# Convolution taps of the last two chunks: two groups of their own, folded taps for three groups, the head's y on VectorE

## The chip, the cores and the metric

The program runs on the 8 NeuronCores of one Trainium2 chip. Each core takes 4 of the 32 sequences and all of the weights; the cores do not wait for each other. The time is the device time of the slowest core, in microseconds (us). A core has five engines that run side by side and meet at semaphores: TensorE (PE in the profile, its weight loads as PEld), VectorE (DVE), ScalarE (ACT), GpSimd (POOL) and SyncE (SP), which here starts the transfers.

## The reference, cut to what matters

Four layers with residuals act on `x` of shape (32 sequences, 256 steps, 256 features):

```python
x = x + rnn(x, cond)              # h = tanh(x_t Wx + h Wh), 256 steps in a row
x = x + spikes(x, cond)           # u = a(u - s) + (1-a)(x_t W + s V); s = u > 1
x = x + moe(x, cond)              # 2 shared experts, 8 routed ones with the gates of the top 2
x = x + ssm(x, cond)

def ssm(x, conv_w, conv_b, Wp, Ws, A, dt, Wo):       # conv_w is cond: K = 32 taps per feature
    conv = conv_b + sum(x_pad[:, k:k + L] * conv_w[k] for k in range(K))
    proj = conv @ Wp + bp                            # 64 columns for b_t, 64 for c_t
    b_t, c_t, u = softplus(proj[..., :64]), tanh(proj[..., 64:]), x @ Ws + bs
    state = decay * state + dt * b_t * u             # one step after the other
    return (c_t * state) @ Wo + bo
```

The change concerns the last layer: its 32 convolution taps, and the step `y = c_t * state`.

## The kernel before

A core holds its 1024 tokens (256 steps of 4 sequences) with the features on the partitions, in two halves of 128 (`kd`). The two recurrences run step by step, one *slot* `g` of the main loop per step. The MoE follows behind them in 9 *chunks* of tokens: 64, seven times 128, and 64. In the text they are chunk 0 to chunk 8, so chunk 7 has 128 tokens and chunk 8 the last 64. After the recurrences (slot 265) the remaining MoE work, all of the end of chunk 7 and most of chunk 8, is dealt out at three parts to a slot. A part is one half of a product: `hidden_part` multiplies a chunk by an expert's first weights into one of three banks (`hid_bank`), and `output_part` multiplies the split hidden values (`hid_hi`, `hid_lo`) by the second weights into `y_bank`. The chain for one expert is: TensorE product, ScalarE activation (L834, L838), VectorE or GpSimd product with the other half or the gate (L1086, L1101, L1230), ScalarE upper half (L846), VectorE lower half (L1106), TensorE output. When a chunk's twelve experts are summed, VectorE adds the sum to the stream (L1115, `x3_done`, "X3" below).

The convolution of the last layer goes over *groups* of chunks (`GROUPS`). For each group the 32 taps are shared out: VectorE multiplies and adds its *own* taps in a bank (`tap`, L1004 and L1006, two instructions per tap, one for each feature half), ScalarE and GpSimd do others as product and addition (L861 and L1241), GpSimd adds both results (`merge`, L1246), TensorE projects (`project`), ScalarE copies the projection out (L782 to L787). For the last group alone 11 taps are *folded*: earlier, ScalarE multiplied the projection by each tap (22 matrices `folded`, one per tap and feature half), and TensorE adds them straight into the projection's bank with 22 f32 matmuls (`fold_taps`, L675). In the profile a product in f32 counts as two MATMUL instructions.

All engines run hand-written programs in a fixed order: an instruction that waits holds up all that stands behind it on its engine. The order comes from tables of slots (`TAP_SLOTS`, `SUMMED_AT`, `PROJECT_AT`, `MOE_SLOTS`) worked out when the program is built. Group 4 is chunk 6 and is worked on in slots 268 to 301, beside the MoE of chunks 7 and 8. The last group is chunks 7 and 8 together, 192 tokens.

After the last X3 comes the tail. TensorE adds the folded taps and projects the last group. The *head* (the first 832 tokens, all groups but the last) takes softplus on ScalarE (`soften`), the drive on GpSimd (L1250, L1252), the scan on VectorE (L1016), y on GpSimd (L1254). The last 192 tokens (`LAST`) take the same steps on ScalarE and VectorE. Then TensorE multiplies y by the output weights chunk by chunk (`outputs`, L711), VectorE or ScalarE adds (`add_out`, `copy_out`), and four transfers store the result. `outputs(0)` waits for the head's y.

Of the kernel before, what the change touches and what calls it, by code (L numbers as in the profile page):

```python
# [172 lines left out]
GROUPS = [(0, 2), (2, 4), (4, 5), (5, 6), (6, 7), (7, 9)]  # L173
# [38 lines left out]
def bank_uses():  # L212

    order = []
    for g in range(SLOTS):
        order += [(kind, n, i // 2) for kind, n, i in moe_at(g) if kind == "hidden" and i % 2 == 0]
        order += [("post", q, 0) for q, at in enumerate(PROJECT_AT) if at == g]
    return order
# [41 lines left out]
for _q, _n in enumerate(SUMMED_TAPS):  # L260
    _at = max(X3_AT[GROUPS[_q][1] - (1 if _q < LAST_GROUP else 2)] + 2, SUMMED_AT[-1][-1] + 2 if SUMMED_AT else 0)
# [5 lines left out]
SLOTS = max(X3_AT[CHUNKS - 1], PROJECT_AT[-1] + 1, TAPS_END[-1], SUMMED_AT[-1][-1] + KD) + 1  # L267
# [37 lines left out]
def additions(q):  # L305

    return sum(n - 1 for n in SUMMED_TAPS[:q])
# [8 lines left out]
def build(nc: bass.Bass, x_t: bass.AP, logs_w: bass.AP, small_w: bass.AP, big_w: bass.AP, out_t: bass.AP, gates_dram: bass.AP):  # L316
    with ExitStack() as ctx:
# [99 lines left out]
        ps_last = view(hid_bank[0], 2 * P)  # L417
        out_banks = [view(b, P) for b in (*rnn_bank, spike_bank, y_bank, *hid_bank[1:], dve_bank)]
# [49 lines left out]
        def bank_of_post(q):  # L468
            return BANK_USES.index(("post", q, 0)) % HID_BANKS
# [17 lines left out]
        HEAD, LAST = slice(0, group(LAST_GROUP).start), group(LAST_GROUP)  # L487
# [9 lines left out]
        SCAN_AFTER = 4  # L497
# [58 lines left out]
        def _(pe):  # L556
# [111 lines left out]
            def fold_taps():  # L668

                pe.wait_ge(folds_done, FOLDED)  # L670
                for f in range(FOLDED):
                    k, kd = divmod(TAP_OPS - FOLDED + f, KD)
                    at = group(LAST_GROUP).start + k * B
                    n = group_size(LAST_GROUP)
                    nc.tensor.matmul(ps_last[:, 0, 0:n], folded[:, f, :], stream[:, kd, at:at + n], start=f == 0, stop=False, skip_group_check=True)  # L675

            def project(q):

                n = group_size(q)
                post = ps_post[bank_of_post(q)] if q < LAST_GROUP else ps_last  # L680
                skip_products = [(skip[:, k, :], stream[:, k, in_stream(group(q))]) for k in range(KD)]
                if q == LAST_GROUP:
                    products(post[0:N_STATE, 1, 0:n], skip_products, first=False)
                    pe.wait_ge(product_added, KD * additions(q + 1))
                    products(post[:, 0, 0:n], [(proj[:, k, :], tap_sum[q % 2][:, k, 0:n]) for k in range(KD)], first=False)
                    pe.wait_ge(taps_done, sum(GROUP_TAPS))
                else:
# [30 lines left out]
            for g in range(SLOTS):  # L718
# [28 lines left out]
                if g in PROJECT_AT:  # L747
# [4 lines left out]
            pe.wait_ge(post_copied, POST_COPIES * LAST_GROUP)  # L752
            fold_taps()
            project(LAST_GROUP)
            for c in range(CHUNKS):
                if c in COPIED:
                    residual(c)
                outputs(c)

        @block.scalar  # L760
        def _(act):
# [40 lines left out]
            for g in range(SLOTS):  # L802
# [62 lines left out]
                if g - 1 in PROJECT_AT:  # L865
# [11 lines left out]

            z_copies(LAST_GROUP)
# [437 lines left out]
```

## Time and profile before

| | us |
|---|---|
| three runs | 382.8, 382.84, 386.6 (median 382.84) |
| the profiled execution | 382.95 |
| its span, core 5 (the slowest) | 380.8 |
| spans of the 8 cores | 377.1 to 380.8 |
| PE busy | 348.3 (91%) |
| DVE, ACT, POOL busy | 294.3 (77%), 261.1 (69%), 217.8 (57%) |

The span runs from a core's first instruction to its last one. The profiled execution took 2.15 us more than its span. The busy share is a mean over stages with different limits, so the stages are read one by one: a timeline row gives the start, the duration, the engine, the line of the kernel, the tile written and the tiles read, and the number of instructions merged in it; a bracket names how long the engine had been idle and who ended that. The granted clock is 1.00 at 2.4 GHz and 0.50 at 1.2 GHz.

### The profile page before, as it was taken

The numbers are of one execution on the slowest core, as the hardware profiler recorded it, in microseconds if no ns is written. First come the engines' busy times: TensorE is split into PE (matmuls) and PEld (weight loads), VectorE is DVE, ScalarE is ACT, GpSimd is POOL, SyncE is SP. The second block draws the span as 40 slices with busy tenths as digits, with TensorE's granted clock in tenths as the row PEclk, the third lists the DMA queues.
The fourth block names the chain that finished last, engine by engine and source line by source line (L and its number), as shares of the span: only waits on it lengthen the run. The fifth ranks groups of instructions, "written<-read, shape, count | busy, mean of one in ns | idle before, by whom it ended". The sixth has DMA issues, their size and how long they took to land.

```text
span 380.8 us, 22428 instructions; the slowest of 8 cores (377.1 to 380.8 us)
## 1 busy us (share of the span) xinstructions
PE 348.3 (91%) x8918; PEld 333.6 (88%) x8918; DVE 294.3 (77%) x1654; ACT 261.1 (69%) x1233; POOL 217.8 (57%) x412
## 2 busy tenths in 40 slices
PE   2589989899999999999999899999999998959896
PEld 2477978799999999999999899899999997959785
DVE  3666688768656799866577699998788989997884
ACT  3554687767667677776577777886877786864814
POOL 2765557832551266438734596577545765993750
PEclk9999999999999999999999999999999999987999
DMA  8994321002000200020002000010001001000003
GB/s 185 295 300 159 114 60 32 4 5 53 11 4 4 60 3 4 7 59 6 3 3 61 3 5 4 5 59 4 4 3 61 4 5 54 8 29 4 2 2 110
DMA packets 6871, 17.13 MB, mean 45 GB/s; under 512 B 1776, under 2 KB 3056, under 8 KB 6768
## 3 DMA queue, kind: packets, MB, share of 16 engines
q1 hardware_dynamic: 6688, 15.70, 14.1%
q8 instruction: 71, 1.16, 1.2%
q14 instruction: 32, 0.26, 0.3%
q10 hardware_dynamic: 80, 0.00, 0.0%
HBM read 14.62 MB, written 1.08 MB: 41 GB/s over the span
## 4 chain that ended last, share of the span: by engine, by line
PE 68%; DVE 20%; issue 4%; ACT 3%; DMA 3%; POOL 0%; SPq 0%; DVEq 0%; ACTq 0%; POOLq 0%
PE rnn_bank L562 21%; PE hid_bank L562 20%; PE spike_bank L562 14%; PE y_bank L562 13%; DVE dve_bank L1006 4%; DVE hid_lo L1106 3%; DMA rows<-big_w 2%; DVE u_mem L1043 2%; DVE w_split L1077 2%; DVE h_split L1052 1%; DVE spikes L1046 1%; DMA small<-small_w 1%; DVE minus_kept L1057 1%; ACT h_split L808 1%; ACT minus_kept L800 0%
## 5 line engine op out<-in xcount | busy, mean ns | idle before, releaser
L562 PE MATMUL rnn_bank<-h_split,wh_split 128*128 128x40 f16 (+3 forms) x3060 | 130.8, 182 | 13.4 <-DVE h_split L1052 5.7
L562 PEld LDWEIGHTS rnn_bank<-h_split,wh_split 128*128 128x128 f16 x3060 | 109.9, 98 | 22.4 <-DVE h_split L1052 9.6
L562 PE MATMUL hid_bank<-stream_split,w_split 128*128 128x128 f16 (+1 forms) x1728 | 120.3, 215 | 4.9 <-DVE act_g L1086 4.0
L562 PEld LDWEIGHTS hid_bank<-stream_split,w_split 128*128 128x128 f16 x1728 | 93.4, 99 | 5.2 <-DVE act_g L1086 4.2
L808 ACT ACTIVATE h_split<-rnn_bank 128x8 f16<-128x8 f32 x255 | 45.1, 177 | 71.6 <-PE rnn_bank L562 69.2
L562 PE MATMUL spike_bank<-spikes,v_split 128*128 128x40 f16 (+3 forms) x2040 | 91.7, 180 | 1.0 <-DVE spikes L1046 0.9
L562 PE MATMUL y_bank<-hid_hi,w_split 128*128 128x128 f16 (+1 forms) x864 | 91.0, 215 | 1.2 <-DVE hid_lo L1106 0.8
L1043 DVE TENSOR_TENSOR u_mem<-spike_bank,minus_kept 128x8 f32<-128x8 f32 x256 | 41.7, 163 | 61.7 <-PE spike_bank L562 56.7
L1241 POOL TENSOR_TENSOR tap_sum<-tap_sum,tap_product 128x128 f32<-128x128 f32 (+2 forms) x114 | 65.3, 582 | 27.7 <-ACT tap_product L861 27.3
L1230 POOL TENSOR_TENSOR hid<-hid,gates_all 128x256 f32<-128x256 f32 (+1 forms) x72 | 58.1, 809 | 38.1 <-ACT hid L838 23.9
L562 PE MATMUL y_bank<-hid_lo,w_split 128*128 128x128 f16 (+1 forms) x432 | 75.0, 215 | 0.0
L1006 DVE SCALAR_TENSOR_TENSOR dve_bank<-stream,small,dve_bank 128x128 f32<-128x128 f32 (+2 forms) x212 | 73.4, 387 | 0.0
L562 PEld LDWEIGHTS spike_bank<-spikes,v_split 128*128 128x128 f16 x2040 | 70.5, 97 | 1.8 <-DVE spikes L1046 1.7
L562 PEld LDWEIGHTS y_bank<-hid_hi,w_split 128*128 128x128 f16 x864 | 66.4, 98 | 2.0 <-DVE hid_lo L1106 1.3
L800 ACT ACTIVATE minus_kept<-u_mem,minus_a 128x4 f32<-128x4 f32 x242 | 58.3, 291 | 14.0 <-DVE u_mem L1043 12.8
L1106 DVE TENSOR_TENSOR hid_lo<-hid,hid_hi 128x256 f16<-128x256 f32 (+1 forms) x108 | 52.2, 484 | 0.9 <-ACT hid_hi L846 0.8
L861 ACT ACTIVATE tap_product<-stream,small 128x128 f32<-128x128 f32 (+2 forms) x114 | 48.7, 434 | 0.1
L846 ACT ACTIVATE hid_hi<-hid 128x256 f16<-128x256 f32 (+1 forms) x108 | 41.9, 390 | 6.3 <-POOL hid L1230 3.4
L1052 DVE TENSOR_TENSOR h_split<-rnn_bank,h_split 128x8 f16<-128x8 f32 x255 | 39.6, 155 | 5.8 <-ACT rnn_bank L809 5.8
L809 ACT ACTIVATE rnn_bank<-rnn_bank 128x8 f32<-128x8 f32 x255 | 43.9, 172 | 0.0
L562 PEld LDWEIGHTS y_bank<-hid_lo,w_split 128*128 128x128 f16 x432 | 41.7, 98 | 0.0
L1046 DVE SCALAR_TENSOR_TENSOR spikes<-spike_bank,minus_kept 128x8 f16<-128x8 f32 x256 | 39.5, 154 | 0.0
(144 smaller groups left out, 454.8 us busy)
## 6 DMA issues: line engine op xcount, KB each, us to landing
rows<-big_w SPq DMA_DIRECT2D x14, 512.0 KB, 9.1
gates_all<-gates_scratch SPq DMA_DIRECT2D x7, 512.0 KB, 3.9
stream<-x_t SPq DMA_DIRECT2D x1, 896.0 KB, 14.0
small<-small_w SPq DMA_DIRECT2D x1, 772.0 KB, 8.6
small<-small_w SPq DMA_DIRECT2D x1, 571.0 KB, 11.3
gates_all<-gates_scratch SPq DMA_DIRECT2D x2, 256.0 KB, 3.5
out_t<-stream SPq DMA_DIRECT2D x2, 256.0 KB, 2.5
small<-small_w SPq DMA_DIRECT2D x1, 384.0 KB, 3.4
```

Of the source, the lines that this page charges most:

```text
L562: last = nc.tensor.matmul(out, w, v, start=first and j == 0, stop=j == len(pairs) - 1, skip_group_check=True)
L800: nc.scalar.activation(minus_kept[(s + 1) % 2][:, k, :], u_mem[:, k, :], ACT.Copy, scale=minus_a[:, k, 0:1]).then_inc(kept, 1)
L808: nc.scalar.activation(h_split[0][:, :, step(g + 1)], at, ACT.Tanh, scale=1.0 / W_SCALE).then_inc(h_hi_done, 1)
L809: nc.scalar.activation(h_exact_of(g + 1), at, ACT.Tanh, scale=1.0 / W_SCALE).then_inc(h_ready, 1)
L861: nc.scalar.activation(to[:, kd, 0:n], stream[:, kd, at:at + n], ACT.Copy, scale=taps[:, kd, k:k + 1]).then_inc(product_done, 1)
L1006: ins = nc.vector.scalar_tensor_tensor(out, window, taps[:, kd, k:k + 1], total, ALU.mult, ALU.add)
L1043: nc.vector.tensor_tensor(u_mem[:], sums, minus_kept[s % 2][:], ALU.subtract).then_inc(membrane, 1)
L1046: nc.vector.scalar_tensor_tensor(spikes[:, :, step(s)], sums, W_SCALE, minus_kept[s % 2][:], ALU.subtract, ALU.is_gt).then_inc(spiked, 1)
L1052: nc.vector.tensor_tensor(h_split[1][:, :, step(g + 1)], h_exact_of(g + 1), h_split[0][:, :, step(g + 1)], ALU.subtract).then_inc(h_lo_don ...
L1106: nc.vector.tensor_tensor(hid_lo[n % SPLITS][:, :, tokens], hid[n % HIDS][:, :, tokens], hid_hi[n % SPLITS][:, :, tokens], ALU.subtract).t ...
L1230: nc.gpsimd.tensor_tensor(hid[n % HIDS][:, :, tokens], hid[n % HIDS][:, :, tokens], gate, ALU.mult).then_inc(gated, 1)
L1241: nc.gpsimd.tensor_tensor(to, to, tap_product[a % 2][:, kd, 0:n], ALU.add).then_inc(product_added, 1)
```

## The change

The last two chunks become groups of their own: group 5 is chunk 7 (128 tokens), group 6 is chunk 8 (64 tokens). Groups 4, 5 and 6 now have the 11 folded taps on TensorE, each into a bank of its own (the two banks of the first recurrence and `hid_bank0`), which are free by then. In the slots of the main loop TensorE does one folded matmul at the end of each slot: 22 of group 4 from slot 268 on, 11 of group 5 from slot 296 on. The other 11 of group 5 and all 22 of group 6 stand after the last X3.

The shares of the 32 taps become (own on VectorE, product and addition on ScalarE and GpSimd, folded): group 4 was (21, 11, 0) and is (10, 11, 11); group 5 was (17, 4, 11) over 192 tokens and is (13, 8, 11) over 128; group 6 is (21, 0, 11) over 64. Group 5 has a merge on GpSimd now. The head still ends at token 832. Its scan stands behind all taps on VectorE, and its y follows there instead of on GpSimd. `add_out` of all chunks stands behind the y of the last 192 tokens. The banks of the outputs change with the banks of the projections.

```diff
-GROUPS = [(0, 2), (2, 4), (4, 5), (5, 6), (6, 7), (7, 9)]
+GROUPS = [(0, 2), (2, 4), (4, 5), (5, 6), (6, 7), (7, 8), (8, 9)]
-SUMMED_TAPS, SUMMED_EVERY = [13, 13, 11, 11, 11, 4], [2, 1, 1, 1, 1, 1]
+SUMMED_TAPS, SUMMED_EVERY = [13, 13, 11, 11, 11, 8, 0], [2, 1, 1, 1, 1, 1, 1]
-FIRST_SUMMED = [TAPS - n for n in SUMMED_TAPS[:-1]] + [EARLY_TAPS - SUMMED_TAPS[-1]]
+FOLDING = [LAST_GROUP - 2, LAST_GROUP - 1, LAST_GROUP]
+FIRST_SUMMED = [TAPS - n for n in SUMMED_TAPS[:-3]] + [TAPS - FOLDED // KD - n for n in SUMMED_TAPS[-3:-1]] + [EARLY_TAPS]
...
+FOLDS_FIRST = {q: X3_AT[GROUPS[q][1] - 1] + 1 for q in FOLDING[:2]}
+FOLDS_IN_SLOTS = {FOLDING[0]: FOLDED, FOLDING[1]: FOLDED // 2}
...
-        ps_last = view(hid_bank[0], 2 * P)
-        out_banks = [view(b, P) for b in (*rnn_bank, spike_bank, y_bank, *hid_bank[1:], dve_bank)]
+        ps_folding = {q: view(b, 2 * P) for q, b in zip(FOLDING, (*rnn_bank, hid_bank[0]))}
+        out_banks = [view(b, P) for b in (rnn_bank[0], spike_bank, y_bank, *hid_bank[1:], dve_bank, rnn_bank[1])]
...
+            def fold_tap(q, f):
+                k, kd = divmod(TAP_OPS - FOLDED + f, KD)
+                at = group(q).start + k * B
+                n = group_size(q)
+                nc.tensor.matmul(ps_folding[q][:, 0, 0:n], folded[:, f, :], stream[:, kd, at:at + n], start=f == 0, stop=False, skip_group_check=True)
...
+                for q, first in FOLDS_FIRST.items():
+                    if g == first:
+                        pe.wait_ge(folds_done, FOLDED)
+                        pe.wait_ge(x1_done, 2 * T // SPIKE_STEPS)
+                        pe.wait_ge(x3_done, GROUPS[q][1])
+                    if first <= g < first + FOLDS_IN_SLOTS[q]:
+                        fold_tap(q, g - first)
...
-            pe.wait_ge(post_copied, POST_COPIES * LAST_GROUP)
-            fold_taps()
+            pe.wait_ge(post_copied, POST_COPIES * (LAST_GROUP - 1))
+            for f in range(FOLDS_IN_SLOTS[LAST_GROUP - 1], FOLDED):
+                fold_tap(LAST_GROUP - 1, f)
+            for f in range(FOLDED):
+                fold_tap(LAST_GROUP, f)
+            project(LAST_GROUP - 1)
             project(LAST_GROUP)
             for c in range(CHUNKS):
                 if c in COPIED:
                     residual(c)
+                if c == OWN_BANK_OF_POST:
+                    pe.wait_ge(post_copied, POST_COPIES * LAST_GROUP + 3)
                 outputs(c)
...
             for i in range(OWN_EARLY, GROUP_TAPS[LAST_GROUP]):
-                if i == OWN_EARLY + SCAN_AFTER:
-                    scan(HEAD, 0)
                 tap(LAST_GROUP, i)
-            add_out(0)
-            add_out(2)
+            scan(HEAD, 0)
+            dve.wait_ge(scanned, 1)
+            nc.vector.tensor_tensor(by_time(y_t, HEAD), by_time(c_t, HEAD), turned(state, HEAD), ALU.mult).then_inc(head_read, 1)
...
             scan(LAST, 1)
-            add_out(4)
...
-            for c in range(6, CHUNKS):
+            for c in range(CHUNKS):
                 if c not in COPIED:
                     add_out(c)
...
-            pool.wait_ge(scanned, 1)
-            nc.gpsimd.tensor_tensor(by_time(y_t, HEAD), by_time(c_t, HEAD), turned(state, HEAD), ALU.mult).then_inc(head_read, 1)
```

How the instructions stand now is shown at three places. The first is TensorE in the MoE, where the first expert of chunk 8 begins (the row of 128x64 products into `hid_bank`). Before:

```order
L562 MATMUL y_bank<-hid_lo,w_split 128x128
L562 MATMUL y_bank<-hid_hi,w_split 128x128
L562 MATMUL hid_bank<-stream_split,w_split 128x64 x24
L562 MATMUL y_bank<-hid_hi,w_split 128x128
L562 MATMUL y_bank<-hid_lo,w_split 128x128
```

And of the change:

```order
L571 MATMUL y_bank<-hid_lo,w_split 128x128
L571 MATMUL y_bank<-hid_hi,w_split 128x128
L681 MATMUL rnn_bank<-stream,folded 128x128
L571 MATMUL hid_bank<-stream_split,w_split 128x64 x18
L681 MATMUL rnn_bank<-stream,folded 128x128
L571 MATMUL hid_bank<-stream_split,w_split 128x64 x6
L571 MATMUL y_bank<-hid_hi,w_split 128x128
```

One f32 matmul of 128 columns stands at the end of each slot, among the f16 products of the experts. The list has 33 such rows ahead of the last X3.

The second place is VectorE from the last X3 on (first row). Before:

```order
L1115 SCALAR_TENSOR_TENSOR stream<-y_bank,stream 128x2x64
L1006 SCALAR_TENSOR_TENSOR dve_bank<-stream,small,dve_bank 128x192 x18
L1016 SCALAR_TENSOR_TENSOR rows<-decay_run,rows 64x832
L1006 SCALAR_TENSOR_TENSOR dve_bank<-stream,small,dve_bank 128x192 x4
L1006 SCALAR_TENSOR_TENSOR conv<-stream,small,dve_bank 128x192 x2
L1030 SCALAR_TENSOR_TENSOR stream<-rnn_bank,small,stream 128x64 x2
L1030 SCALAR_TENSOR_TENSOR stream<-spike_bank,small,stream 128x128 x2
L1126 TENSOR_TENSOR rows<-rows 64x192
```

And of the change:

```order
L1137 SCALAR_TENSOR_TENSOR stream<-y_bank,stream 128x2x64
L1028 SCALAR_TENSOR_TENSOR dve_bank<-stream,small,dve_bank 128x128 x8
L1028 SCALAR_TENSOR_TENSOR conv<-stream,small,dve_bank 128x128 x2
L1026 TENSOR_SCALAR dve_bank<-stream,small 128x64 x2
L1028 SCALAR_TENSOR_TENSOR dve_bank<-stream,small,dve_bank 128x64 x38
L1028 SCALAR_TENSOR_TENSOR conv<-stream,small,dve_bank 128x64 x2
L1038 SCALAR_TENSOR_TENSOR rows<-decay_run,rows 64x832
L1143 TENSOR_TENSOR rows<-rows 64x832
L1146 TENSOR_TENSOR rows<-rows 64x192
```

24 instructions of 192 columns with the scan between them have become 10 of 128 and 42 of 64 columns, the scan (64x832) behind them all, and the head's y after it. The adds of the outputs (`stream<-...`) are no longer ahead of the last 192 tokens' steps.

The third place is TensorE from the last X3 on. Before:

```order
L675 MATMUL hid_bank<-stream,folded 128x192 x22
L562 MATMUL hid_bank<-stream,small 64x192 x2
L562 MATMUL hid_bank<-tap_sum,small 128x192 x2
L562 MATMUL hid_bank<-conv,small 128x192 x2
L562 MATMUL rnn_bank<-rows,w_out_dt 128x64 x2
```

And of the change:

```order
L681 MATMUL rnn_bank<-stream,folded 128x128 x11
L681 MATMUL hid_bank<-stream,folded 128x64 x22
L571 MATMUL rnn_bank<-conv,small 128x128 x2
L571 MATMUL rnn_bank<-stream,small 64x128 x2
L571 MATMUL hid_bank<-stream,small 64x64 x2
L571 MATMUL hid_bank<-conv,small 128x64 x2
L571 MATMUL rnn_bank<-rows,w_out_dt 128x64 x2
```

The folded taps are narrower and more, there are two projections, and the first product of the outputs (last row) still follows them.

## Rows read from the trace of the kernel before

**Rows 1.** All cores: span, mean granted TensorE clock.

```profile
core 4: 380.4 us, clock 0.994
core 5: 380.8 us, clock 0.991
```

**Rows 2.** Core 5, stretches: PE, PEld, DVE, ACT, POOL busy (instructions), clock, DMA.

```profile
330.00:335.00 5.00, 5.00 (x81) 4.71 (x81) 4.82 (x16) 4.63 (x16) 5.00 (x9) 1.00 0.02 5
335.00:340.00 5.00, 2.18 (x57) 2.06 (x54) 5.00 (x17) 3.47 (x12) 5.00 (x9) 1.00 0.15 53
```

**Rows 3.** Timeline of PE, core 5, from the MoE of chunk 8 on.

```profile
336.67 0.51 PE L562 MATMUL hid_bank<-stream_split,w_split 128*128 128x64 f16 x12
341.23 0.82 PE L562 MATMUL hid_bank<-stream_split,w_split 128*128 128x64 f16 x12 [4.04 <-DVE act_g L1086]
...
354.07 0.65 PE L562 MATMUL hid_bank<-stream,small 128*64 128x128 f32 x4
354.66 0.20 PE L562 MATMUL y_bank<-hid_hi,w_split 128*128 128x64 f16 x1
...
358.47 0.47 PE L562 MATMUL y_bank<-hid_hi,w_split 128*128 128x64 f16 x2
...
359.65 7.42 PE L675 MATMUL hid_bank<-stream,folded 128*128 128x192 f32 x44 [0.38 <-DVE stream L1115]
...
370.07 0.66 PE L562 MATMUL rnn_bank<-rows,w_out_dt 64*128 64x64 f32 x4
...
376.48 1.10 PE L562 MATMUL rnn_bank<-rows,w_out_dt 64*128 64x128 f32 x8
```

**Rows 4.** Waits of PE on core 4, 330 to 381 us: total, times, longest.

```profile
PE hid_bank L562 <- DVE act_g L1086: 2.5, 1, 2.5
PE y_bank L562 <- DVE hid_lo L1106: 0.8, 1, 0.8
```

**Rows 5.** Core 4, stretches of 1 us: PE busy (instructions), granted clock, DMA.

```profile
342.00:343.00 1.00, 1.00 (x18) 0.50 0.00 0
...
345.00:346.00 1.00, 1.00 (x22) 0.80 0.00 0
```

**Rows 6.** Timeline of DVE on core 4: the last X3.

```profile
358.75 0.29 DVE L1115 SCALAR_TENSOR_TENSOR stream<-y_bank,stream 128x128 f32<-128x128 f32 x1 [0.62 <-PE y_bank L562]
```

**Rows 7.** Timeline of DVE, core 5.

```profile
335.18 1.11 DVE L1006 SCALAR_TENSOR_TENSOR dve_bank<-stream,small,dve_bank 128x128 f32<-128x128 f32 x4
...
340.89 0.28 DVE L1086 SCALAR_TENSOR_TENSOR act_g<-act_t,hid_bank 128x128 f32<-128x128 f32 x1
...
359.30 0.29 DVE L1115 SCALAR_TENSOR_TENSOR stream<-y_bank,stream 128x128 f32<-128x128 f32 x1 [0.62 <-PE y_bank L562]
359.51 5.94 DVE L1006 SCALAR_TENSOR_TENSOR dve_bank<-stream,small,dve_bank 128x192 f32<-128x192 f32 x18
365.36 1.88 DVE L1016 TENSOR_TENSOR_SCAN rows<-decay_run,rows 64x832 f32<-64x832 f32 x1
...
377.62 0.47 DVE L1030 SCALAR_TENSOR_TENSOR stream<-rnn_bank,small,stream 128x64 f32<-128x64 f32 x2 [1.06 <-PE rnn_bank L562]
```

**Rows 8.** Groups of DVE, 323 to 381 us, core 5: busy us, mean ns.

```profile
L1133 DVE TENSOR_TENSOR rows<-rows 64x192 f32<-64x192 f32 x1 | 0.5, 475 | 0.0
L1126 DVE TENSOR_TENSOR rows<-rows 64x192 f32<-64x192 f32 x1 | 0.3, 340 | 0.0
```

**Rows 9.** Timeline of POOL, core 5.

```profile
339.28 2.98 POOL L1241 TENSOR_TENSOR tap_sum<-tap_sum,tap_product 128x128 f32<-128x128 f32 x6
...
356.82 0.51 POOL L1230 TENSOR_TENSOR hid<-hid,gates_all 128x128 f32<-128x128 f32 x1
...
362.98 1.96 POOL L1252 TENSOR_TENSOR rows<-rows 64x832 f32<-64x832 f32 x1
367.31 2.35 POOL L1254 TENSOR_TENSOR rows<-rows 64x832 f32<-64x832 f32 x1 [2.37 <-DVE rows L1016]
```

**Rows 10.** Timeline of ACT, core 5.

```profile
357.76 1.28 ACT L870 ACT_TABLE_LOAD   x1
```

More of the change, by code:

```diff
@@ L216, in bank_uses @@
         order += [(kind, n, i // 2) for kind, n, i in moe_at(g) if kind == "hidden" and i % 2 == 0]
-        order += [("post", q, 0) for q, at in enumerate(PROJECT_AT) if at == g]
+        order += [("post", q, 0) for q, at in enumerate(PROJECT_AT) if at == g and q not in FOLDING]
     return order
@@ L260 @@
 for _q, _n in enumerate(SUMMED_TAPS):
+    if not _n:
+        SUMMED_AT.append([])
+        continue
     _at = max(X3_AT[GROUPS[_q][1] - (1 if _q < LAST_GROUP else 2)] + 2, SUMMED_AT[-1][-1] + 2 if SUMMED_AT else 0)
@@ L305, in additions @@
 def additions(q):
-    return sum(n - 1 for n in SUMMED_TAPS[:q])
+    return sum(n - 1 for n in SUMMED_TAPS[:q] if n)
 def wait(engine, sem, value):
@@ L484, in wait_bank @@
                 engine.wait_ge(evacuated, shared_before(n) + 1)
-        HEAD, LAST = slice(0, group(LAST_GROUP).start), group(LAST_GROUP)
+        HEAD, LAST = slice(0, group(LAST_GROUP - 1).start), slice(group(LAST_GROUP - 1).start, TOKENS)
         by_time = lambda ap, s: ap[:, s].rearrange("p (t b) -> p t b", b=B)
@@ L496, in build @@
         POST_COPIES = 4
-        SCAN_AFTER = 4
+        OWN_BANK_OF_POST = 6
         COPIED = range(1, CHUNKS, 2)
@@ L666, in route @@
                                      for k in range(KD) for a, b in PASSES], first=False).then_inc(router_sums, 1)
[L668 to L675, printed above, removed]
+            def fold_tap(q, f):
[3 more added lines that the diff above has]
+                nc.tensor.matmul(ps_folding[q][:, 0, 0:n], folded[:, f, :], stream[:, kd, at:at + n], start=f == 0, stop=False, skip_group_check=True)
             def project(q):
                 n = group_size(q)
-                post = ps_post[bank_of_post(q)] if q < LAST_GROUP else ps_last
+                post = post_of(q)
                 skip_products = [(skip[:, k, :], stream[:, k, in_stream(group(q))]) for k in range(KD)]
@@ L683, in project @@
                     products(post[0:N_STATE, 1, 0:n], skip_products, first=False)
-                    pe.wait_ge(product_added, KD * additions(q + 1))
-                    products(post[:, 0, 0:n], [(proj[:, k, :], tap_sum[q % 2][:, k, 0:n]) for k in range(KD)], first=False)
                     pe.wait_ge(taps_done, sum(GROUP_TAPS))
@@ L688, in project @@
                     pe.wait_ge(merged, q + 1)
-                    wait_bank(pe, BANK_USES.index(("post", q, 0)))
-                last = products(post[:, 0, 0:n], [(proj[:, k, :], conv[q % 2][:, k, 0:n]) for k in range(KD)], first=q < LAST_GROUP)
+                    if q not in FOLDING:
+                        wait_bank(pe, BANK_USES.index(("post", q, 0)))
+                last = products(post[:, 0, 0:n], [(proj[:, k, :], conv[q % 2][:, k, 0:n]) for k in range(KD)], first=q not in FOLDING)
                 if q < LAST_GROUP:
@@ L881, in _ @@
             nc.scalar.preload_act_table_set("gelu_and_others")
+            c_copy(LAST_GROUP - 1)
             c_copy(LAST_GROUP)
@@ L995, in tap @@
                 wait(dve, taps_done, done + i - KD + 1)
+                if i == GROUP_TAPS[q] - KD:
+                    wait(dve, post_sums, q - 1)
                 if k == 0:
@@ L999, in tap @@
                             dve.wait_ge(x3_done, GROUPS[q][1] - 1)
-                        wait(dve, post_sums, q - 1)
                         if q == 0:
```

20 lines of the change are left out of this document (11 added, 9 removed).

## The prediction

> **What bounds the kernel now.** I read the spans of all cores first, then busy time by stretches, then TensorE's timeline and waits, then the other engines around each wait.
>
> Core 5 is the slowest, core 4 is 0.4 us behind it [rows 1]. Up to about 335 us TensorE is the bound: it is busy 5.00 of 5.00 us at the full clock [rows 2]. In the next stretch it is busy 2.18 of 5 and VectorE 5.00. The timeline names the wait: TensorE ends a row at 337.18 (336.67 + 0.51) and has nothing to do for 4.04 us until VectorE's `act_g` [rows 3], which starts at 340.89 behind rows of group 4's taps [rows 7]. On core 4 the same wait is 2.5 us [rows 4]. Behind it the granted clock is 0.50: on core 4 for all of 342 to 345 and for 0.4 us of the next one, whose mean is 0.80 (0.6 at 1.00, 0.4 at 0.50) [rows 5]. That is 3.4 us at 1.2 GHz, in which 1.7 us of full-clock work is done, so 1.7 us are lost. After that TensorE is the bound again up to the last X3, but for a wait of 0.8 us on `hid_lo` [rows 4] and two gaps of about 0.25 us like the one in the row at 358.47, where two products take 0.47 and a lone one 0.20 [rows 3].
>
> The last X3 ends at 359.59 on core 5 [rows 7], at 359.04 on core 4 [rows 6]. Then VectorE is the bound: 18 taps, the scan, 6 more taps [rows 7]. GpSimd's y of the head ends at 369.66 (367.31 + 2.35) [rows 9], the outputs start at 370.07 [rows 3], which is X3 + 10.5, the last add ends at 378.09 [rows 7], 8.0 later, and the store takes the 2.7 to the span's end [rows 1]. X3 to end is 21.2 us.
>
> **The folded taps ahead of the last X3.** 33 folds, two f32 instructions each, go into a TensorE that is full. Price: two f32 products of 128 columns among f16 ones take 354.07 to 354.66 [rows 3], 0.295 each. 33 x 0.295 = 9.7 us. The row shows four instructions in a run, not a lone pair. The bounds: 22 folds of 192 columns take 7.42 [rows 3], 0.337 each; scaled by columns that is 0.225 (7.4 us in all), unscaled 0.34 (11.1 us). I take 0.295, since that row has this width and these neighbours. The weights of such a product stay 128 columns wide however few columns stream through.
>
> What these 9.7 us run into: 19 of them (slots 268 to 286) stand ahead of the place where TensorE now waits, 5.6 us. That is more than either wait, so the wait for `act_g` goes, 4.04 us on core 5 and 2.5 on core 4. VectorE loses 4 taps ahead of `act_g` (15 there were, 11 there are), 4 x 0.255 = 1.0 us, so it is no later than before; 0.255 is 1.11 less the 0.09 by which a row of taps overlaps the next one (359.51 + 5.94 against 365.36), over 4 [rows 7]. What is late next there is TensorE itself. With no wait, no drop of the clock: 1.7 us come back. The 0.8 and twice 0.25 us of gaps close as well, since TensorE now comes later to work whose ScalarE and GpSimd chain isn't moved: 1.3 us. The rest of group 4's taps that VectorE loses (18) lie where it waits for TensorE anyway: nothing.
>
> X3 on core 4: 359.04 + 9.7 - 2.5 - 1.7 - 1.3 = 363.2. On core 5, with 4.04 for 2.5 and at least the same for the clock: 362.3 at most. So core 4 becomes the slowest.
>
> **The tail.** VectorE has 10 taps of 128 columns at 0.255 = 2.6, and 42 of 64 columns. For 64 columns: an add of the outputs of that width, same kind of instruction with a bank read, takes 0.47 for two [rows 7], less 0.09 and halved 0.19; the step from 192 (5.85 / 18 = 0.325) to 128 (0.255), taken once more, gives 0.185. 42 x 0.19 = 8.0. Bounds: a third of 0.325, 0.11 (4.6), and 0.255 (10.7). The taps that were 24 x 0.325 = 7.8 are 10.6: splitting the group saves columns and pays more starts. The scan stays 1.88 [rows 7] but now comes after them all.
>
> The head's y moves from GpSimd (2.35, [rows 9]) to VectorE. Its like is L1133, 192 columns in 0.475, against 0.340 for the sum L1126 of the same size [rows 8]. L1133 reads the state turned, with a jump at every element. With one column a nanosecond in L1126 the fixed part is 0.14; the rest of L1133 scaled from 192 to 832 columns gives 1.6. Bounds: 1.0 at L1126's rate, 2.35 as on GpSimd.
>
> The Trainium skill (SBUF — State Buffer, section Door 1) says that consecutive accesses run at full rate only within a line of 16 bytes and pay at each new line. The trace agrees, 0.475 against 0.340; without that rule the y would be 1.0 and the total 0.6 lower.
>
> Outputs start at X3 + 0.1 + 2.6 + 8.0 + 1.9 + 1.6 + 0.2 of hand-overs = 14.4, where they started at 10.5: 3.9 us more.
>
> Beside it lies: GpSimd's ten additions behind its last gate (which ends at 357.33, 2.3 ahead of X3), 10 x 0.5 = 5.0 [rows 9], and a merge under 1: X3 + 3.7. ScalarE's seven products run alongside, then a table load of 1.28 [rows 10] and two passes like GpSimd's in size: under X3 + 6. GpSimd's two steps of the drive, 1.96 each [rows 9]: X3 + 10 at most, and the scan is due at 10.7. Without that cover every microsecond would count in full. TensorE's 11 folds and 22 narrow ones (the last row of [rows 3] has four products in 1.10, under 0.28 each), 9.3 at most, with the first projection X3 + 10.6, then the last projection behind the last tap at about 11.3. ScalarE's copies and a second table load let y of the last 192 tokens come at about X3 + 19.4; TensorE wants it at 14.4 + 5.8 + 0.6 = 20.8. Moving `add_out` to the end costs nothing while that holds.
>
> But TensorE now idles from about X3 + 11.3 to X3 + 14.4. After an idle time of 2.5 us the clock was 0.50 for 3.4 us [rows 4, 5]. The outputs are one chain of f32 products on TensorE, so I add the same 1.7 us.
>
> From the outputs' start on: 8.0 + 1.7 + 2.7. Tail: 14.4 + 12.4 = 26.8. The four stores come closer together than before; up to 1 us, taken as nothing and kept in the range.
>
> **Sum.** Core 4: 363.2 + 26.8 = 390.0. The profiled execution took 382.95, 2.15 more than its span [rows 1]: 392.1. The median of the runs shown is 382.84, 0.1 less. I forecast **392 us**, 2.4% slower. About 1% is what a measurement of this kernel can tell from no change.
>
> **Rivals.**
> *The folds hide* (not slower). If the f32 pairs slip between the f16 products at little cost, only the wait, the clock and the gaps count: X3 on core 4 is 353.5 + 33p with price p, the total 382.5 + 33p. It decides from p = 0.13 down, where the total is within 1% of before. At p = 0.085, two matmuls at the pace of the 12 in 0.51 [rows 3], it is 385. For it: ends of matmuls are modelled, so a full TensorE may have room. Against: the row of f32 products took 0.295 each in the same surroundings. Chance 0.11.
> *Cheap folds.* At 0.225, 2.3 us less: 390; with narrow taps at 0.11 as well, 3.4 less again: 386. Chance 0.17.
> *The clock holds in the tail.* TensorE's idle time is shorter, or split by the last projection: 390.4. Against it are the waits of 2.5 and 4.04 us, each followed by 0.50. Chance 0.15.
> *Dear folds or stores in a queue.* Folds at 0.34 add 1.5, the stores up to 1, y at GpSimd's pace 0.7: 395. Chance 0.10.
> My forecast keeps 0.47.
>
> **How the numbers follow.** The predicted time is the likeliest case, 392. The range takes in the cheap-fold case with its narrow taps and the dear case: 386 to 396; what hides more lies below. Faster by over 1% would need the folds and the tail's taps both near nothing: 0.02. Within 1%: the hiding case and the far end of cheap folds, 0.11. Slower by over 1%: 0.87.
>
> **What will show it.** In the profile after, the wait of TensorE on `act_g` is gone and no 0.50 stands around 342 to 346; each fold moves the next f16 product by about 0.3; the last X3 ends near 363 on the slowest core; 38 taps of 64 columns run in one row of about 7.3 us; the scan starts 10.7 behind X3; y takes 1.6; TensorE then idles about 3 us, and 0.50 shows in the outputs. I am wrong if a fold moves its neighbours by less than 0.13, if the wait on `act_g` stays, or if the narrow taps run at 0.11.

## The result: 396 us, and where the time went

The changed kernel took 396.0 us (median of four runs, 395.6 to 398.3), the kernel before in the same comparison 383.1. The ratio is 1.034, with a 95% interval of 1.031 to 1.038. The direction was forecast, the size was not: the forecast was 392, its range ended at 396. One execution in all the runs below (392.95 us, of the kernel with five folded taps) had a whole die at a lower clock, and its ratio leaves it out.

The profiled execution took 396.26 us; its slowest core is core 1. Span and clock of that core:

```profile
core 1: 394.5 us, clock 0.971
```

TensorE's waits on that core from 325 us on (total, times, longest), to be read beside [rows 4]:

```profile
PE rnn_bank L571 <- DVE rows L1143: 2.7, 1, 2.7
PE hid_bank L571 <- DVE conv L1028: 1.9, 1, 1.9
PE rnn_bank L681 <- DVE stream L1137: 0.4, 1, 0.4
PE y_bank L571 <- DVE stream L1137: 0.3, 1, 0.3
```

The waits for `act_g` and `hid_lo` are gone. Two new ones stand in the tail: 1.9 us ahead of the last projection, and 2.7 us ahead of the outputs, until VectorE has the head's y (L1143). The timeline of VectorE on core 1, the counterpart of [rows 7], from the last X3 to the last add:

```profile
363.09 0.29 DVE L1137 SCALAR_TENSOR_TENSOR stream<-y_bank,stream 128x128 f32<-128x128 f32 x1 [1.39 <-PE y_bank L571]
363.30 2.15 DVE L1028 SCALAR_TENSOR_TENSOR dve_bank<-stream,small,dve_bank 128x128 f32<-128x128 f32 x8
...
366.38 7.38 DVE L1028 SCALAR_TENSOR_TENSOR dve_bank<-stream,small,dve_bank 128x64 f32<-128x64 f32 x38
...
374.05 1.87 DVE L1038 TENSOR_TENSOR_SCAN rows<-decay_run,rows 64x832 f32<-64x832 f32 x1
375.96 1.56 DVE L1143 TENSOR_TENSOR rows<-rows 64x832 f32<-64x832 f32 x1
...
391.23 0.48 DVE L1052 SCALAR_TENSOR_TENSOR stream<-spike_bank,small,stream 128x64 f32<-128x64 f32 x2 [2.44 <-PE spike_bank L571]
```

Up to the y this is the tail as forecast: taps, scan and y end 14.1 us behind X3. What follows is not: from the end of the y to that of the last add 14.2 us pass, where they were 8.4 [rows 7, 9]. The timeline of TensorE on core 1, beside [rows 3]:

```profile
363.44 2.72 PE L681 MATMUL rnn_bank<-stream,folded 128*128 128x128 f32 x22 [0.38 <-DVE stream L1137]
366.00 5.02 PE L681 MATMUL hid_bank<-stream,folded 128*128 128x64 f32 x44
...
374.19 0.66 PE L571 MATMUL hid_bank<-conv,small 128*128 128x64 f32 x4 [1.86 <-DVE conv L1028]
377.57 1.11 PE L571 MATMUL rnn_bank<-rows,w_out_dt 64*128 64x64 f32 x4 [2.72 <-DVE rows L1143]
378.61 1.22 PE L571 MATMUL spike_bank<-stream,small 128*128 128x128 f32 x4
...
390.24 0.95 PE L571 MATMUL spike_bank<-rows,w_out_dt 64*128 64x64 f32 x4
```

The first output product, four instructions of 64 columns, took 0.66 us [rows 3]; here it takes 1.11. From the second row of the outputs on there is no bracket: TensorE waits for nobody, it is slow. Stretches of 2 us on core 1 (busy time of PE, PEld, DVE, ACT and POOL, then the granted clock):

```profile
372.00:374.00 2.00, 0.33 (x5) 0.19 (x3) 2.00 (x12) 0.87 (x3) 0.00 (x0) 1.00 0.00 0
374.00:376.00 2.00, 0.66 (x4) 0.52 (x4) 1.97 (x3) 1.07 (x4) 0.00 (x0) 0.74 0.00 0
376.00:378.00 2.00, 0.43 (x2) 0.43 (x3) 1.97 (x3) 0.36 (x1) 0.00 (x0) 0.50 0.00 0
378.00:380.00 2.00, 2.00 (x9) 1.66 (x9) 1.06 (x3) 0.00 (x0) 0.00 (x0) 0.50 0.01 4
...
390.00:392.00 2.00, 1.19 (x7) 1.00 (x5) 0.48 (x2) 0.63 (x2) 0.00 (x0) 0.50 0.37 131
```

The clock falls while TensorE has little to do, about 375 us, and stays at 0.50 (1.2 GHz) to the end, although TensorE is shown busy 2.00 of 2.00 us from 378 on. It is so on all eight cores. On cores 0, 6 and 7 it fell during the last projection already, behind the 1.9 us alone, on the other five 0.1 to 2.0 us into the 2.7. The last projection on core 7, which takes 1.02 us there in place of 0.66, and the stretch in which it ends:

```profile
370.75 1.02 PE L571 MATMUL hid_bank<-conv,small 128*128 128x64 f32 x4 [1.85 <-DVE conv L1028]
```

```profile
371.00:372.00 1.00, 0.77 (x4) 0.58 (x3) 1.00 (x1) 0.19 (x1) 0.00 (x0) 0.50 0.00 0
```

The sum, step by step (forecast for core 4, measured on core 1, the slowest now):

| | forecast | measured |
|---|---|---|
| end of the last X3 | 363.2 | 363.38 |
| X3 to the first output product | 14.4 | 14.19 |
| first output product to the end of the last add | 9.7 (8.0 + 1.7) | 14.14 |
| last add to the end of the span | 2.7 | 2.79 |
| span | 390.0 | 394.5 |

One term holds all but 0.1 us of the error. That the first row agrees to 0.2 is in part chance: from X3 of chunk 6 to X3 of chunk 8 core 1 took 0.5 less than was forecast for core 4, and it began that stretch 0.7 later than core 4 had before.

### The profile page after: what moved, and what is told of

The parts are those of the page before. It is cut to its first block, busy times and chain, and to the rows that moved or that the text cites. A ratio compares the mean times of both kernels' runs of the same rounds, so it can differ in the third digit from the quotient of the medians.

```text
span 394.5 us, 22669 instructions; the slowest of 8 cores (390.2 to 394.5 us)
## 1 busy us (share of the span) xinstructions
PE 361.4 (92%) x9010; PEld 346.5 (88%) x9010; DVE 292.4 (74%) x1667; ACT 264.9 (67%) x1245; POOL 217.9 (55%) x420
## 4 chain that ended last, share of the span: by engine, by line
PE 73%; DVE 15%; issue 5%; ACT 3%; DMA 2%; POOL 1%; SPq 0%; DVEq 0%; POOLq 0%; ACTq 0%
PE rnn_bank L571 22%; PE hid_bank L571 20%; PE y_bank L571 14%; PE spike_bank L571 14%; DVE dve_bank L1028 3%; PE rnn_bank L681 2%; DVE u_mem L1065 2%; DMA small<-small_w 2%; DVE hid_lo L1128 1%; DVE w_split L1099 1%; DVE h_split L1074 1%; ACT h_split L826 1%; DVE spikes L1068 1%; DVE minus_kept L1079 1%; PE dve_bank L571 1%
## 5 line engine op out<-in xcount | busy, mean ns | idle before, releaser
L571 PE MATMUL rnn_bank<-h_split,wh_split 128*128 128x40 f16 (+3 forms) x3060 | 130.8, 182 | 13.6 <-DVE h_split L1074 5.1
L1260 POOL TENSOR_TENSOR tap_sum<-tap_sum,tap_product 128x128 f32<-128x128 f32 (+2 forms) x122 | 67.5, 564 | 27.1 <-ACT tap_product L879 26.6
L1028 DVE SCALAR_TENSOR_TENSOR dve_bank<-stream,small,dve_bank 128x128 f32<-128x128 f32 (+3 forms) x220 | 70.2, 366 | 0.0
L818 ACT ACTIVATE minus_kept<-u_mem,minus_a 128x4 f32<-128x4 f32 x242 | 58.4, 291 | 14.2 <-DVE u_mem L1065 13.0
L879 ACT ACTIVATE tap_product<-stream,small 128x128 f32<-128x128 f32 (+2 forms) x122 | 51.3, 429 | 0.2
```

The lines of the kernel that those rows point to most:

```text
L571: last = nc.tensor.matmul(out, w, v, start=first and j == 0, stop=j == len(pairs) - 1, skip_group_check=True)
L818: nc.scalar.activation(minus_kept[(s + 1) % 2][:, k, :], u_mem[:, k, :], ACT.Copy, scale=minus_a[:, k, 0:1]).then_inc(kept, 1)
L879: nc.scalar.activation(to[:, kd, 0:n], stream[:, kd, at:at + n], ACT.Copy, scale=taps[:, kd, k:k + 1]).then_inc(product_done, 1)
L1028: ins = nc.vector.scalar_tensor_tensor(out, window, taps[:, kd, k:k + 1], total, ALU.mult, ALU.add)
L1260: nc.gpsimd.tensor_tensor(to, to, tap_product[a % 2][:, kd, 0:n], ALU.add).then_inc(product_added, 1)
```

## The experiments

### The clock in the outputs: fill the idle time

The theory: TensorE's idle time ahead of the outputs takes the clock, and the outputs don't get it back. The rival: the adds and copies of the outputs, which now stand behind other work, set the pace. The filler is a row of f16 products that nobody reads, into a bank that is free then.

```diff
+            def fill(n):
+                for _ in range(n):
+                    nc.tensor.matmul(ps_y[:, 0, 0:P], w_split[0][:, 0:P], stream_split[0][:, 0, 0:P], start=True, stop=True, skip_group_check=True)
...
             project(LAST_GROUP - 1)
+            fill(30)
             project(LAST_GROUP)
+            fill(45)
             for c in range(CHUNKS):
```

> The changed kernel, with 75 f16 products of 128 columns that nobody reads put into TensorE's idle time ahead of the outputs: 30 behind the first projection of the tail, 45 behind the last one (about 0.056 us each at the full clock, 1.7 and 2.5 us, for idle times of 1.86 and 2.72 us on core 1). Theory (the idle time takes the clock, and the outputs then run at 1.2 GHz to their end): the granted clock stays 1.00 in the outputs, the stretch from their start to the last add falls from 14.1 to about 8.0 us, the time from 396 to about 390. Rival 1 (the outputs are slow because their adds and copies stand behind other work on VectorE and ScalarE): the stretch stays 12 us or more and the time 394 to 396. Rival 2 (the filler doesn't count, the clock falls all the same): clock 0.50, time 396.

Measured: 390.6 us, ratio to the kernel before 1.0185 (1.012 to 1.025). The timeline of TensorE on its slowest core, core 2:

```profile
371.33 1.85 PE L702 MATMUL y_bank<-stream_split,w_split 128*128 128x128 f16 x30
...
373.98 2.68 PE L702 MATMUL y_bank<-stream_split,w_split 128*128 128x128 f16 x45
376.88 0.66 PE L571 MATMUL rnn_bank<-rows,w_out_dt 64*128 64x64 f32 x4 [0.22 <-DVE rows L1149]
377.46 0.71 PE L571 MATMUL spike_bank<-stream,small 128*128 128x128 f32 x4
...
383.83 0.55 PE L571 MATMUL spike_bank<-rows,w_out_dt 64*128 64x64 f32 x4
```

The first output product takes 0.66 again, the residual behind it 0.71 for 1.22, and from the first output product to the end of the last add it is 8.0 us on every core. Work that computes nothing made the kernel 5.4 us faster (1.6%, by the two ratios to the kernel before). The rival falls: the adds stand where they stood.

### The clock in the outputs: the same filler, too late

```diff
+                if c == 2:
+                    fill(75)
                 if c == OWN_BANK_OF_POST:
```

> The changed kernel, with the same 75 f16 products put not into the idle time but between the second and the third chunk of the outputs, where the clock is already 0.50. Theory 1 (the outputs' f32 products don't bring the clock back, packed f16 products do, as behind the wait in the kernel before): the granted clock returns to 1.00 within about 4 us of the block's start and the rest of the outputs runs at the full clock; the block costs 5 to 7 us, the rest gives back 5: 395 to 399. Theory 2 (once fallen, the clock stays at 0.50 in this stage whatever runs): 0.50 to the end, the block costs 8 us: about 404.

Measured: 397.0 us. The slowest core, core 6, first TensorE's timeline:

```profile
378.74 1.22 PE L571 MATMUL spike_bank<-rows,w_out_dt 64*128 64x128 f32 x4
379.89 6.18 PE L702 MATMUL y_bank<-stream_split,w_split 128*128 128x128 f16 x75
386.00 0.71 PE L571 MATMUL y_bank<-rows,w_out_dt 64*128 64x128 f32 x4
```

and then stretches of 2 us:

```profile
380.00:382.00 2.00, 2.00 (x20) 2.00 (x20) 0.00 (x0) 1.97 (x4) 0.00 (x0) 0.50 0.00 0
382.00:384.00 2.00, 2.00 (x23) 2.00 (x22) 0.86 (x3) 0.50 (x2) 0.00 (x0) 0.56 0.00 0
384.00:386.00 2.00, 2.00 (x38) 1.90 (x35) 0.00 (x0) 0.00 (x0) 0.00 (x0) 1.00 0.00 0
```

In the block the clock comes back, here about 3.9 us after its start (1.4 to 4.5 us by core), and the outputs behind it run at the full clock (0.71). So the clock does return in this stage, but in the changed kernel the stage's own products didn't bring it back in 14 us. Theory 1 holds.

### The kernel before, with a longer idle time

If the idle time is the cause, the kernel before must show the same loss when its y is made late. One more GpSimd pass is put ahead of the y; its result isn't used.

```diff
             pool.wait_ge(scanned, 1)
+            nc.gpsimd.tensor_tensor(by_time(z_abs, HEAD), by_time(c_t, HEAD), turned(state, HEAD), ALU.mult)
             nc.gpsimd.tensor_tensor(by_time(y_t, HEAD), by_time(c_t, HEAD), turned(state, HEAD), ALU.mult).then_inc(head_read, 1)
```

> The kernel before with one more GpSimd pass of about 2.35 us ahead of the head's y (its result is read by nobody), so that TensorE idles about 2.9 us ahead of the outputs in place of 0.5, and nothing else changes. Theory (such an idle time costs the whole output stage its clock): clock 0.50 in the outputs, their 8.0 us become about 13.5 to 14, the time is 383 + 2.4 + about 5.5 = 391. The loss as the prediction priced it (3.4 us at half clock, 1.7 lost): 387. Rival (an idle time of 2.9 us does nothing to the clock here): 385.4.

Measured: 389.1 us, ratio 1.014 (1.008 to 1.020). The cores went two ways. On core 1 the folded taps had run partly at half clock (9.10 us for 7.42, as on four cores more), so TensorE came later to the end of its projection and idled 0.98 us; on core 4 it idled 0.51 and, behind the projection, 1.89. The first output row of core 1 and of core 4, and a stretch of 5 us of each:

```profile
370.26 0.66 PE L562 MATMUL rnn_bank<-rows,w_out_dt 64*128 64x64 f32 x4 [0.98 <-POOL rows L1255]
```

```profile
369.84 0.66 PE L562 MATMUL rnn_bank<-rows,w_out_dt 64*128 64x64 f32 x4 [1.89 <-POOL rows L1255]
```

```profile
375.00:380.00 5.00, 2.77 (x21) 2.39 (x20) 1.89 (x7) 1.49 (x5) 0.00 (x0) 0.88 0.49 174
```

```profile
375.00:380.00 5.00, 5.00 (x21) 4.33 (x20) 1.84 (x7) 1.40 (x5) 0.00 (x0) 0.50 0.32 118
```

On the five cores with 0.98 the outputs kept the full clock and took 8.0 us; on the three with 1.89 they ran almost wholly at 0.50 and took 13.3 to 13.6. So the loss of a whole output stage belongs to no part of the change: it comes with the idle time, on three cores of the kernel before too. That 0.98 us alone would be short enough isn't shown, as the five cores that kept the clock had just lost it and got it back in the folded taps. The median is 1.9 us under the 391 expected; the slowest core of the profiled execution has the loss in full, and began its tail early.

### Which idle time, and how short

Filler in the second gap only (the line `fill(30)` is left out):

> The changed kernel with filler products in the second of TensorE's two idle times only (45 behind the last projection); the first, 1.86 us ahead of that projection, stays. It tells which idle time takes the clock. If the longer second one (2.72) does it: clock 1.00 in the outputs, 390 to 391, as with both filled. If 1.86 us are enough: the clock falls in or behind the filler, and as the filler is packed f16 work it may come back in it or in the outputs; 392 to 396, perhaps on some cores only.

Measured: 391.6 us. The row of the filler on core 0, and on core 1:

```profile
372.02 4.30 PE L702 MATMUL y_bank<-stream_split,w_split 128*128 128x128 f16 x45
```

```profile
370.31 2.67 PE L702 MATMUL y_bank<-stream_split,w_split 128*128 128x128 f16 x45
```

Behind the same 1.86 us of idle time the filler ran mostly at half clock on cores 0, 2, 4 and 6 (3.8 to 4.3 us) and at the full clock on the other four (2.7). Where the clock had fallen it was back before the outputs began, which then start 15.7 to 15.8 us behind the start of X3 and not 14.5. So 1.86 us can be enough, and isn't always.

Filler in both gaps, and the head's y back on GpSimd, which leaves about 1 us idle:

```diff
             scan(HEAD, 0)
-            dve.wait_ge(scanned, 1)
-            nc.vector.tensor_tensor(by_time(y_t, HEAD), by_time(c_t, HEAD), turned(state, HEAD), ALU.mult).then_inc(head_read, 1)
...
+            pool.wait_ge(scanned, 1)
+            nc.gpsimd.tensor_tensor(by_time(y_t, HEAD), by_time(c_t, HEAD), turned(state, HEAD), ALU.mult).then_inc(head_read, 1)
```

> The changed kernel with the filler products of the first experiment (so that the clock holds), and the head's y back on GpSimd. It prices the move of y by itself: GpSimd takes 2.35 us and a hand-over, VectorE 1.56. Theory: the outputs start 0.8 to 1.0 us later than with y on VectorE, the last 192 tokens' steps on VectorE come 1.6 earlier and are not waited for; the filler ends 0.8 us too soon, an idle time of about 1.1 us, too short for the clock to fall. Time 391 to 392 against 390.6. If the move is worth nothing: 390.6.

Measured: 395.3 us; the expectation was wrong on the clock. The y itself is priced as expected: the outputs start 15.31 behind the start of X3 (core 0), with y on VectorE 14.49 (core 2 of the first experiment), 0.82 more. But the clock fell on six of the eight cores, 1.6 to 2.6 us into the outputs. Core 1:

```profile
375.63 0.66 PE L571 MATMUL rnn_bank<-rows,w_out_dt 64*128 64x64 f32 x4 [1.04 <-POOL rows L1277]
...
377.54 1.06 PE L571 MATMUL y_bank<-rows,w_out_dt 64*128 64x128 f32 x4
```

The first row runs at the full clock (0.66), the third chunk at half (1.06 where the first experiment has 0.61). So 1.04 us of idle time followed by the outputs was enough on six cores, where 0.98 was enough on none of the five above. What decides between them these runs don't settle; that a gap of a microsecond ahead of the outputs is a risk they do show.

### The folded products in the slots

31 of the 33 folded products in the main loop are left out:

```diff
-                    if first <= g < first + FOLDS_IN_SLOTS[q]:
-                        fold_tap(q, g - first)
+                    if g == first:
+                        fold_tap(q, 0)
```

> The changed kernel with 31 of the 33 folded products of the main loop left out (one for each group stays, to open its bank; the result of the convolution is short of these taps). It prices a folded product in the slots, and tells whether the folds or the shorter VectorE list took the wait for act_g away. Price 0.28 each (theory): the stretch from X3 of chunk 6 to X3 of chunk 8, now 35.9 us on every core, falls by 8.7 to 27.2, plus what comes back of waits: if VectorE's four taps less don't suffice, 1.5 to 3 us of wait for act_g and about 1.7 us of clock behind it, so 30 to 32. If the folds were hidden work, the stretch stays near 35.9. Time about 388 to 392 against 396.

Measured: 392.5 us; from X3 of chunk 6 to X3 of chunk 8 31.5 to 33.1 us, in the changed kernel 35.9 on every core. The wait for `act_g` is back, 2.9 us: VectorE's shorter list didn't remove it, TensorE's own lateness did. On core 2 the clock stayed at 1.00 behind that wait (on core 0 the same wait, 2.91, was followed by 0.50):

```profile
343.51 0.52 PE L571 MATMUL hid_bank<-stream_split,w_split 128*128 128x64 f16 x12 [2.86 <-DVE act_g L1108]
```

So core 2 gives the price cleanly. Its X3 of chunk 6 to X3 of chunk 7 took 21.91 us, 19.05 without the wait; with 21 folds more it is 24.71: 0.27 each.

One part of the change alone, on the kernel before: group 4 folded, all else as it was. The core of the edit:

```diff
-FIRST_SUMMED = [TAPS - n for n in SUMMED_TAPS[:-1]] + [EARLY_TAPS - SUMMED_TAPS[-1]]
+FIRST_SUMMED = [TAPS - n - (FOLDED // KD if q == 4 else 0) for q, n in enumerate(SUMMED_TAPS[:-1])] + [EARLY_TAPS - SUMMED_TAPS[-1]]
...
+                if X3_AT[6] + 1 <= g < X3_AT[6] + 1 + FOLDED:
+                    f = g - X3_AT[6] - 1
+                    k, kd = divmod(TAP_OPS - FOLDED + f, KD)
+                    at = group(4).start + k * B
+                    nc.tensor.matmul(ps_four[:, 0, 0:P], folded[:, f, :], stream[:, kd, at:at + P], start=f == 0, stop=False, skip_group_check=True)
```

> The kernel before with one part of the change alone: 11 taps of group 4 as 22 folded products of 128 columns on TensorE, one a slot from slot 268 on, in a bank of their own. Groups 5 and 6 stay one group, the tail and the head's y stay as before. By the prediction's own terms with the price measured since (0.25 to 0.28 us a fold): 22 x 0.27 = 5.9 us more on TensorE, less the wait for act_g (2.5 or 4.0), 1.7 of clock and up to 1.3 of gaps: between +0.4 and -1.5 us ahead of the last X3, and the tail as before: 381.5 to 384, the same time within 1%. Rival 1 (the folds are what made the changed kernel slow): +4 us or more, 387 or above. Rival 2 (they fill idle time only): 377 to 379.

Measured: 384.2 us against 383.8, ratio 1.0006 (0.999 to 1.003): no difference in the time, and both rivals fall. It is a balance of the slowest cores: from X3 of chunk 6 to X3 of chunk 8 every core now takes 34.4 us, where it was 34.8 on core 5, 33.7 on two cores and 32.2 on five. So the 22 folds cost about what the longest wait and the clock behind it give back, and 2.2 us more than that on most cores. By subtraction, what made the changed kernel slower lies in the rest of the change: 1.5 us in this stretch (34.4 to 35.9), which has the 11 folds of group 5, and the tail.

### Fewer folds

Five taps of group 4 folded instead of eleven, and fewer of VectorE's taps ahead of the `act_g` on which TensorE waits:

```diff
-                room = min(room, cost) + (SLOT_ROOM if g < CHAIN_SLOTS else LATE_ROOM * late) - busy
+                room = min(room, cost) + (SLOT_ROOM if g < CHAIN_SLOTS else (LATE_ROOM if g > 286 else 0.8) * late) - busy
...
+                if 271 <= g < 281:
+                    f = FOLDED - 10 + g - 271
```

> The kernel before with only 5 taps of group 4 as 10 folded products (slots 271 to 280), and VectorE's taps of group 4 dealt out a little later, so that 15 and not 24 of them stand ahead of the act_g on which TensorE waits. Tail as before. TensorE gets 10 x 0.27 = 2.7 us more, act_g comes 9 x 0.255 = 2.3 us earlier against it: together 5, more than either wait (2.5, 4.0). So the wait and the 1.7 us of clock behind it go: X3 of chunk 8 by 1.5 (cores with the wait of 2.5) to 3 us (those with 4.0) earlier, time 380 to 382. Rival (VectorE is the bound there: the taps put off are late for the tail): the last taps of group 4 or the early ones of the last group run past X3, time 383 or more.

Measured: 381.0 us, ratio 0.993 (0.990 to 0.996). From X3 of chunk 6 to X3 of chunk 8 it is 31.0 us on every core, where it was 32.2 to 34.8 before. The edit does two things, ten folds on TensorE and nine instructions of VectorE's taps fewer ahead of the `act_g`; the later taps alone were not run, so how much of the gain is theirs isn't shown. TensorE's waits on its slowest core, core 4:

```profile
PE y_bank L566 <- DVE hid_lo L1120: 1.0, 1, 1.0
PE hid_bank L679 <- DVE stream L1129: 0.4, 1, 0.4
PE y_bank L566 <- DVE stream L1129: 0.3, 1, 0.3
```

On that core the clock fell behind these short waits, and the folded taps of the last group took 9.09 us; on core 5, with the same waits, 7.42:

```profile
358.62 9.09 PE L679 MATMUL hid_bank<-stream,folded 128*128 128x192 f32 x44 [0.38 <-DVE stream L1129]
```

So filler was put into the wait for `hid_lo` and into the one for the last X3, and the kernel without it was run again beside it:

```diff
+                if n == UNITS * CHUNKS - 3 and mt == 0:
+                    fill(15)
...
+            fill(6)
             pe.wait_ge(x3_done, CHUNKS)
```

> The kernel with 5 taps of group 4 folded (the one of the run before), with 21 f16 products that nobody reads: 15 (0.84 us) where TensorE waits 0.98 us for hid_lo ahead of chunk 8's last experts, 6 (0.33 us) where it waits 0.38 us for the last X3. In the run before, on cores 4 and 6, the clock fell behind these two waits and the folded taps of the last group took 9.1 us for 7.4: the outputs started 11.7 behind X3 for 10.4. Theory (these short waits take the clock on some cores): with the filler the clock stays 1.00 and the outputs start 10.4 to 10.5 behind X3 on every core; the slowest core gains up to 1.2 us, the median 379.5 to 381 against 381.0. Rival (the filler products are in the way, or the clock falls all the same): 381 or more.

> The kernel with 5 taps of group 4 folded, once more and on the same chip as its variant with filler: 380 to 382, 0.5 to 1% below the kernel before, as in its first run (381.0, ratio 0.993).

Measured: with filler 379.8 us, ratio 0.988 (0.985 to 0.991); without it 380.4, ratio 0.989 (0.985 to 0.992). The folded taps took 7.42 on all eight cores with filler, and 9.10 on two of eight without. In the time the two can't be told apart; both beat the kernel before by about 1% and the changed kernel by 4%.

## Why the prediction missed, step by step

**The step that failed** is the clock in the tail: "After an idle time of 2.5 us the clock was 0.50 for 3.4 us [rows 4, 5]. The outputs are one chain of f32 products on TensorE, so I add the same 1.7 us." That the clock would be 0.50 in the outputs was right. The size was carried over from another stage. In [rows 5] packed f16 products (one right behind the other) follow the wait, and the clock came back in 3.4 us. In the outputs it never came back. The term measures 6.1 us (14.14 less 8.0), not 1.7, and the filler that holds the clock takes the whole of it away. The rows of before showed nothing of outputs at half clock, so the term needed two bounds, 1.7 and the whole stage at half pace (8.0 more), and got one. Nor was 3.4 us a fixed length in the trace of before: on core 5, behind the wait of 4.04, the clock was 0.50 for 6.8 us. Its stretches of 1 us:

```profile
340.00:341.00 1.00, 0.00 (x0) 0.00 (x0) 1.00 (x5) 0.82 (x4) 1.00 (x3) 0.59 0.04 8
...
346.00:347.00 1.00, 1.00 (x23) 1.00 (x21) 0.13 (x1) 0.44 (x3) 0.00 (x0) 0.50 0.00 0
347.00:348.00 1.00, 1.00 (x28) 1.00 (x26) 1.00 (x5) 0.33 (x2) 0.46 (x1) 1.00 0.00 0
```

The idle time was in part wrong too. The forecast has a single one of about 3 us ahead of the outputs. There were two, 1.86 us ahead of the last projection and 2.72 behind it, as the tail's folds took 7.6 us where 9.3 at most were counted, and on three cores the clock was gone before the second began.

**The rival on the clock** (it holds in the tail, 390.4) did not come true, but its number did: with the clock held by filler the kernel takes 390.6. So the other terms add up to within a microsecond, some of them by cancelling, as the next paragraphs show.

**The folds.** 0.295 forecast, 0.27 measured, 0.8 us over 33. In the changed kernel's timeline on core 1 a fold moves the next f16 product by 0.28 (342.44 to 342.72):

```profile
342.44 0.44 PE L681 MATMUL rnn_bank<-stream,folded 128*128 128x128 f32 x2
342.72 0.69 PE L571 MATMUL hid_bank<-stream_split,w_split 128*128 128x64 f16 x18
```

The rivals with hidden or cheap folds (0.085, 0.225) fall. The estimate from the load time in the Trainium skill (TensorE: Matmul & The Clock Gate, section LDWEIGHTS) was 0.21; the trace has 0.27, so the measurement decides.

**What the folds replace.** As forecast: the wait for `act_g` is gone on every core, no 0.50 stands between 320 and 368 us, and the gap on `hid_lo` closed. From X3 of chunk 6 to X3 of chunk 8 the forecast for core 4 was 32.2 + 4.2 = 36.4; it is 35.9. The reason was right too: with the folds left out the wait is back. That core 4 would be the slowest was wrong, and by luck harmless: X3 of chunk 6 stands anywhere from 322.6 to 327.6 us, by core and by execution, in the kernels of this study. On core 4 it was 326.5 and is 322.9, on core 1 it was 326.1 and is 327.2. Why is open.

**VectorE's tail.** 38 taps of 64 columns took 7.38 (7.3 announced), the scan starts 10.67 behind X3 (10.7), the y takes 1.56 (1.6). By the Trainium skill (SBUF — State Buffer, section Door 1) each access that crosses to a new line of 16 bytes pays. The trace agrees in so far as the y took 1.56, where the plain rate of L1126 gives 1.0; no run here changes the step between the elements.

**The cover.** GpSimd's drive ended at X3 + 8.0 (forecast at most 10), ahead of the scan. The y of the last 192 tokens is ready at 384.1, and chunk 7's output, which waits for it, starts at 389.2. `add_out` at the end cost nothing. With the clock held by filler (core 2 of the first experiment) that y ends 19.3 behind X3 and chunk 7's output starts at 20.6, where 19.4 and 20.8 were forecast. In GpSimd's timeline of the changed kernel on core 1:

```profile
369.39 1.96 POOL L1271 TENSOR_TENSOR rows<-rows 64x832 f32<-64x832 f32 x1
```

## What to carry to other kernels

The price of a fallen clock is not a constant. It is at most half of the time that TensorE works at 0.50: 1.7 of 3.4 us in the MoE of before, 6.1 of 14.1 in the outputs, and in these runs the length of that time went with what followed. When a change opens a gap on TensorE, even of about a microsecond, ahead of a chain like these outputs, bound the loss by that whole stage at 1.2 GHz, and look for work, useful or not, to put in the gap. A measured stall on a bound engine is a budget: 22 folded products spent all of it, and ten, with fewer of VectorE's taps ahead of the stall, left a gain of about 1%.

## What was not expected of the hardware

- TensorE shown busy 2.00 of 2.00 us at 0.50 for 14 us without a return of the clock (f32 products of the outputs), while packed f16 products brought it back 1.4 to 4.5 us after their start in the same stage.
- F32 products can bring it back as well. On core 4 of the kernel with five folded taps the 44 products of 192 columns, which start at 358.62, ran at half clock first and at the full clock then (9.09 us in all, 7.42 elsewhere). Stretches of 1 us of that core:

```profile
360.00:361.00 1.00, 1.00 (x4) 1.00 (x4) 1.00 (x4) 0.00 (x0) 1.00 (x1) 0.50 0.00 0
...
363.00:364.00 1.00, 1.00 (x8) 1.00 (x8) 1.00 (x4) 0.00 (x0) 0.78 (x1) 1.00 0.00 0
```

- The same gap goes two ways: behind 1.86 us of idle time the clock fell on four cores and not on four, behind 2.9 us on core 0 and not on core 2. Behind 1.04 us and then outputs it fell on six of eight. Shorter ones did it as well: behind waits of 1.0 and 0.4 us ahead of the last group's folded taps it fell on two of eight cores with five folded taps, and behind 0.8 and 0.4 on core 6 of the kernel before (9.10 us for 7.42).
